# Early stages in bf16 with GpSimd casts, copies moved between engines, and the exponential in halves

**Profile.** One profiled execution on the slowest core, in us unless ns is written; L12 is line 12 of the kernel. 1 busy time (PEld: TensorE's weight loads), 2 busy tenths in 40 slices (PEclk: granted clock), 3 DMA queues, 4 the chain that ended last, 5 costly groups with the idle time before them and its releaser, 6 DMA issues.

```text
span 2230.6 us, 21381 instructions; the slowest of 8 cores (2197.4 to 2230.6 us)
## 1 busy us (share of the span) xinstructions
PE 1909.5 (86%) x8904; PEld 929.0 (42%) x8904; DVE 242.3 (11%) x455; ACT 609.5 (27%) x596; POOL 129.3 (6%) x207
## 2 busy tenths in 40 slices
PE   4567999888883159999999999999997979979796
PEld 4562446343342124444444444444443434434342
DVE  3440000000003830000000000000000010010101
ACT  1214124556556621111111111111113222222120
POOL 0000000000001210000000000000000000010101
PEclk8766998778886569999999999999998999989898
DMA  6520013000002422222222222222223121131301
GB/s 196 170 95 0 1 48 123 1 0 1 1 1 109 156 94 76 76 76 76 76 76 76 76 76 76 76 76 76 76 76 104 38 80 62 37 101 40 102 24 57
DMA packets 42803, 154.90 MB, mean 69 GB/s; under 512 B 6229, under 2 KB 6614, under 8 KB 37334
## 3 DMA queue, kind: packets, MB, share of 16 engines
q0 software_dynamic: 23984, 84.00, 11.2%
q1 hardware_dynamic: 18726, 69.55, 9.7%
HBM read 103.29 MB, written 16.78 MB: 54 GB/s over the span
## 4 chain that ended last, share of the span: by engine, by line
PE 81%; ACT 7%; DVE 4%; DMA 4%; issue 3%; POOL 0%; SPq 0%; DVEq 0%; ACTq 0%; POOLq 0%
PE PS L942 20%; PE PS L957 19%; PE PS L1082 18%; PE PS L468 5%; PE PS L553 3%; PE PS L319 3%; PE PS L568 3%; DMA out<-arena 2%; ACT arena L597 1%; PE PS L617 1%; PE PS L518 1%; PE PS L590 1%; PE PS L584 1%; PE PS L506 1%; ACT arena L445 1%
## 5 line engine op out<-in xcount | busy, mean ns | idle before, releaser
L1082 PE MATMUL PS<-arena 128*128 128x512 bf16 x1956 | 450.2, 385 | 50.0 <-DVE arena L1021 41.2
L942 PE MATMUL PS<-arena 128*128 128x512 bf16 x2048 | 455.3, 381 | 5.3 <-DMA arena<-wu 5.3
L957 PE MATMUL PS<-arena 128*128 128x512 bf16 x1984 | 438.7, 379 | 0.0
L1082 PEld LDWEIGHTS PS<-arena 128*128 128x128 bf16 x1956 | 193.1, 99 | 291.9 <-issue 68.6
L942 PEld LDWEIGHTS PS<-arena 128*128 128x128 bf16 x2048 | 201.2, 98 | 248.8 <-issue 9.3
L957 PEld LDWEIGHTS PS<-arena 128*128 128x128 bf16 x1984 | 193.9, 98 | 234.3
L966 ACT ACTIVATE arena<-PS,sgc_s 128x1024 bf16<-128x1024 f32 x64 | 71.4, 1116 | 735.4 <-PE PS L951 735.4
L1049 ACT ACTIVATE arena<-arena 128x2048 bf16<-128x2048 int8 x64 | 121.8, 1910 | 345.1 <-PE PS L1071 336.0
L597 ACT ACTIVATE arena<-PS 128x1024 bf16<-128x1024 f32 x128 | 129.4, 1025 | 68.8 <-PE PS L584 68.8
L974 DVE TENSOR_TENSOR arena<-arena 128x1024 bf16<-128x1024 bf16 x64 | 44.3, 693 | 851.4 <-ACT arena L969 851.4
L468 PE MATMUL PS<-arena 128*128 128x512 bf16 x496 | 124.9, 409 | 8.2 <-ACT arena L445 8.2
(11 more groups left out here) (108 smaller groups left out, 1066.1 us busy)
## 6 DMA issues: line engine op xcount, KB each, us to landing
arena<-wg POOLq DMA_DIRECT2D x64, 512.0 KB, 3.5
arena<-wu POOLq DMA_DIRECT2D x64, 512.0 KB, 4.2
arena<-win SPq DMA_DIRECT2D x16, 1024.0 KB, 6.0
arena<-x SPq DMA_DIRECT2D x16, 1024.0 KB, 8.1
arena<-wd SPq DMA_DIRECT2D x64, 256.0 KB, 2.6
arena<-patT SPq DMA_DIRECT2D x16, 512.0 KB, 3.6
x1sp<-arena SPq DMA_DIRECT2D x8, 1024.0 KB, 4.3
arena<-x1sp POOLq DMA_DIRECT2D x32, 256.0 KB, 5.2
```

Source lines behind the costliest of these rows:

```text
L942: En.matmul(PG[:, half * 512:half * 512 + 512], wgb[:, hc * 128:(hc + 1) * 128], x1nT3[:, hc, half * 512:half * 512 + 512], start=(hc == 0 ...
L957: En.matmul(PU2[:, half * 512:half * 512 + 512], wub[:, hc * 128:(hc + 1) * 128], x1nT3[:, hc, half * 512:half * 512 + 512], start=(hc == ...
L1082: En.matmul(PS[:, j * 512:(j + 1) * 512], fuse3[:, ic, j * 128:(j + 1) * 128], wdb[:, c * 512:(c + 1) * 512], start=(ic == 0), stop=(ic == ...
```

**Starting point.**

- time, two runs: 2221.16 and 2286.03 us, median 2253.6 us
- the profiled execution: time, span of its slowest core: 2232.24 us, 2230.6 us
- granted TensorE clock of that core, mean over the span: 0.889 of full speed
- busy: TensorE, ScalarE, VectorE, GpSimd: 86%, 27%, 11%, 6% of the span
- fold stage / pattern stage, by the chain of waits: first fold at 20.18 us, stage over by 176.71 / 312.67 to 387.41 us
- 1024 KB of `W_in`, 512 KB of patterns: issue to landing: 6.0 us, 3.6 us (medians)
- VectorE copy of one fold half out of PSUM (32 of them): 1225 ns each, 39.2 us in all

**Reference program.**

```python
# x: (2, 4096, 2048); H = 16 heads, D = 128, M = 1024 stored patterns
n  = layernorm(x)
q  = (rms_norm(n, norm_query_w) @ W_in.T).reshape(B, S, H, D) @ W_q.T
k  = stored_patterns @ W_k.T
v  = stored_patterns @ W_v.T
p  = softmax(einsum('bshd,hmd->bhsm', q * sigmoid(beta), k))
a  = einsum('bhsm,hmd->bshd', p, v).reshape(B, S, H * D)
x  = x + (rms_norm(a, norm_retrieved_w) + n)
y  = layernorm(x)
g  = silu((y @ w_gate) * s_gate) * ((y @ w_up) * s_up)     # int8 weights, 8192 wide
out = x + (g @ w_down) * s_down
```

**Change tried.** Four parts:

- Fold and pattern stage: the loaded float32 tiles are cast to bf16 by GpSimd into buffers of their own, and the matmuls take bf16 on both sides. The next load into a float32 buffer waits for the cast, not for the matmuls. The three float32 copies of the small matrices go.
- The fold's results are copied out of PSUM by ScalarE instead of VectorE.
- Three 128x1 operations of each block's normalisation move from ScalarE to VectorE.
- Attention: the 1024-wide exponential becomes two of 512, and the score matmuls of the tile after next wait for halves. The copies of sums and values at a head's end move from ScalarE to VectorE.

```diff
         def emit_fold(h):
+            winb = bfv(O_WIN[h % 2], 2048)
             winf = f32v(O_WINF[h % 2], 2048)
-            wait(Rt, sW[h % 2], win_ld[h])
+            wait(Rg, sW[h % 2], win_ld[h])
+            if h >= 2:
+                wait(Rg, cT, fold_mm_val[h - 2])
+            tcv = cG.tick()
+            Rg(lambda En, winb=winb, winf=winf:
+               En.tensor_copy(winb, winf).then_inc(cG.h, 1))
+            win_cv[h] = tcv
+            if h + 2 < H:
+                win_load(h + 2)
+            wait(Rt, cG, tcv)
...
                 if h >= 1:
-                    wait(Rt, cV, fold_evac_val[h - 1][hf])
+                    wait(Rt, cS, fold_evac_val[h - 1][hf])
...
-                                     winf[:, ec * 128:(ec + 1) * 128],
-                                     wqT32[:], start=True, stop=True).then_inc(cT.h, 1))
+                                     winb[:, ec * 128:(ec + 1) * 128],
+                                     wqT[:], start=True, stop=True).then_inc(cT.h, 1))
...
-                Rv(lambda En, d=dst3, s=src3, hf=hf:
-                   En.tensor_copy(d[:, hf * 8:hf * 8 + 8, :],
-                                  s[:, hf * 8:hf * 8 + 8, :]).then_inc(cV.h, 1))
+                Rs(lambda En, d=dst3, s=src3, hf=hf:
+                   En.activation(d[:, hf * 8:hf * 8 + 8, :],
+                                 s[:, hf * 8:hf * 8 + 8, :], AF.Copy).then_inc(cS.h, 1))
...
         for k in range(NT + 2):
             if 0 <= k - 1 < NT:
                 B_S2(k - 1)
+                B_V1b(k - 1)
+                B_S2b(k - 1)
                 B_T1(k - 1)
...
+            patf = f32v(O_PATF[h % 2], 1024)
...
             if h >= 2:
-                wait(Ry, cT, e_mm_val[h - 2])
-            dma(Ry, sW[h % 2], pat, patT_d[h])
+                wait(Ry, cG, pat_cv[h - 2])
+            dma(Ry, sW[h % 2], patf, patT_d[h])
...
+            Rg(lambda En, pat=pat, patf=patf:
+               En.tensor_copy(pat, patf).then_inc(cG.h, 1))
+            pat_cv[h] = tcv
+            wait(Rt, cG, tcv)
...
+                for half in range(2):
+                    wait(Rs, cT, t1h[half])
+                    t2 = cS.tick()
+                    Rs(lambda En, mc=mc, half=half, psb=psb:
+                       En.activation(eT[:, mc * 1024 + half * 512:mc * 1024 + half * 512 + 512],
+                                     psb[:, half * 512:half * 512 + 512],
+                                     AF.Exp).then_inc(cS.h, 1))
+                    eh[half] = t2
+                exp_halves.append(eh)
+                exp_vals.append(eh[1])
...
-            Rs(lambda En: En.activation(srow[:], PSS[0:1, :], AF.Copy).then_inc(cS.h, 1))
-            t5 = cS.tick()
-            Rs(lambda En, usb=usb: En.activation(usb, PU, AF.Copy).then_inc(cS.h, 1))
+            Rv(lambda En: En.tensor_copy(srow[:], PSS[0:1, :]).then_inc(cV.h, 1))
+            t5 = cV.tick()
+            Rv(lambda En, usb=usb: En.tensor_copy(usb, PU).then_inc(cV.h, 1))
```

More of the change, by code:

```diff
@@ L80, in _build_nc @@
         wvT = ctx.enter_context(nc.sbuf_tensor("wvT_s", [128, 128], BF16))
-        wqT32 = ctx.enter_context(nc.sbuf_tensor("wqT32_s", [128, 128], F32))
-        wkT32 = ctx.enter_context(nc.sbuf_tensor("wkT32_s", [128, 128], F32))
-        wvT32 = ctx.enter_context(nc.sbuf_tensor("wvT32_s", [128, 128], F32))
         nqw = ctx.enter_context(nc.sbuf_tensor("nqw_s", [128, EC], F32))
@@ L247, in _build_nc @@
         dma(Rg, dG, wvT[:], wvT_d)
-        dma(Ry, dC, wqT32[:], wqT_d)
-        dma(Ry, dC, wkT32[:], wkT_d)
-        dma(Ry, dC, wvT32[:], wvT_d)
         dc_consts = dC.n
@@ L289, in _build_nc @@
         fold_evac_val = [None] * H
+        win_cv = [None] * H
         win_ld = [None] * H
@@ L295, in win_load @@
             if h >= 2:
-                wait(Ry, cT, fold_mm_val[h - 2])
+                wait(Ry, cG, win_cv[h - 2])
             dma(Ry, sW[h % 2], winf, win_d[h])
@@ L311, in emit_fold @@
                     if ec8 == 7:
-                        Rt(lambda En, winf=winf, ec=ec:
+                        Rt(lambda En, winb=winb, ec=ec:
                            En.matmul(PF[:, ec * 128:(ec + 1) * 128],
-                                     winf[:, ec * 128:(ec + 1) * 128],
-                                     wqT32[:], start=True, stop=True).then_inc(cT.h, 1))
+                                     winb[:, ec * 128:(ec + 1) * 128],
+                                     wqT[:], start=True, stop=True).then_inc(cT.h, 1))
                     else:
                         cT.n -= 1
-                        Rt(lambda En, winf=winf, ec=ec:
+                        Rt(lambda En, winb=winb, ec=ec:
                            En.matmul(PF[:, ec * 128:(ec + 1) * 128],
-                                     winf[:, ec * 128:(ec + 1) * 128],
-                                     wqT32[:], start=True, stop=True))
+                                     winb[:, ec * 128:(ec + 1) * 128],
+                                     wqT[:], start=True, stop=True))
                 if hf == 1:
                     fold_mm_val[h] = t1
[L324 to L327, removed]
-                Rv(lambda En, d=dst3, s=src3, hf=hf:
-                   En.tensor_copy(d[:, hf * 8:hf * 8 + 8, :],
-                                  s[:, hf * 8:hf * 8 + 8, :]).then_inc(cV.h, 1))
+                wait(Rs, cT, t1)
+                t2 = cS.tick()
+                Rs(lambda En, d=dst3, s=src3, hf=hf:
+                   En.activation(d[:, hf * 8:hf * 8 + 8, :],
+                                 s[:, hf * 8:hf * 8 + 8, :], AF.Copy).then_inc(cS.h, 1))
                 if fold_evac_val[h] is None:
@@ L371, in B_S2 @@
         def B_S2(j):
-            xt = f32v(O_XT[j % 3], 2048)
-            nqs = bfv(O_NQS[j % 2], 2048)
             W = 32 + j * 16
@@ L379, in B_S2, with B_V1b, B_S2b @@
                                        wrk[:, W + 8:W + 9]).then_inc(ss.h, 1))
[L380 to L387, removed]
+            b_sqrt_val[j] = t
+        def B_V1b(j):
+            W = 32 + j * 16
+            wait(Rv, ss, b_sqrt_val[j])
+            chain2_val[j] = VC(
+                lambda En, W=W: En.tensor_mul(wrk[:, W + 11:W + 12], wrk[:, W + 10:W + 11],
+                                              wrk[:, W + 13:W + 14]),
+                lambda En, j=j, W=W: En.tensor_mul(bbs[:, j:j + 1], wrk[:, W + 9:W + 10],
+                                                   wrk[:, W + 13:W + 14]),
+                lambda En, j=j, W=W: En.tensor_scalar(a1s[:, j:j + 1], wrk[:, W + 9:W + 10],
+                                                      1.0, None, ALU.add),
+                final=cV)
+        def B_S2b(j):
+            xt = f32v(O_XT[j % 3], 2048)
+            nqs = bfv(O_NQS[j % 2], 2048)
+            W = 32 + j * 16
+            wait(Rs, cV, chain2_val[j])
             if j >= 2:
@@ L423, in _build_nc @@
         b_ld_val = [None] * NT
+        b_sqrt_val = [None] * NT
+        chain2_val = [None] * NT
         win_ld[0], win_ld[1] = pre_win_ld
@@ L485, in _build_nc @@
         e_evac_val = [None] * H
+        pat_cv = [None] * H
         for h in range(H):
-            pat = f32v(O_PATF[h % 2], 1024)
+            pat = bfv(O_PAT[h % 2], 1024)
+            patf = f32v(O_PATF[h % 2], 1024)
             PK = PS[:, (h % 2) * 1024:(h % 2) * 1024 + 1024]
@@ L490, in _build_nc @@
             if h >= 2:
-                wait(Ry, cT, e_mm_val[h - 2])
-            dma(Ry, sW[h % 2], pat, patT_d[h])
+                wait(Ry, cG, pat_cv[h - 2])
+            dma(Ry, sW[h % 2], patf, patT_d[h])
             ldv = sW[h % 2].n
-            wait(Rt, sW[h % 2], ldv)
+            wait(Rg, sW[h % 2], ldv)
+            if h >= 2:
+                wait(Rg, cT, e_mm_val[h - 2])
+            tcv = cG.tick()
+            Rg(lambda En, pat=pat, patf=patf:
+               En.tensor_copy(pat, patf).then_inc(cG.h, 1))
+            pat_cv[h] = tcv
+            wait(Rt, cG, tcv)
             if h >= 2:
@@ L500, in _build_nc @@
                     Rt(lambda En, pat=pat, half=half, PK=PK:
-                       En.matmul(PK[:, half * 512:half * 512 + 512], wkT32[:],
+                       En.matmul(PK[:, half * 512:half * 512 + 512], wkT[:],
                                  pat[:, half * 512:half * 512 + 512], start=True,
@@ L514, in _build_nc @@
                        En.matmul(PV[:, mc * 128:(mc + 1) * 128], pat[:, mc * 128:(mc + 1) * 128],
-                                 wvT32[:], start=True, stop=True).then_inc(cT.h, 1))
+                                 wvT[:], start=True, stop=True).then_inc(cT.h, 1))
                 else:
@@ L518, in _build_nc @@
                        En.matmul(PV[:, mc * 128:(mc + 1) * 128], pat[:, mc * 128:(mc + 1) * 128],
-                                 wvT32[:], start=True, stop=True))
+                                 wvT[:], start=True, stop=True))
             e_mm_val[h] = t1
@@ L539, in _build_nc @@
         exp_vals = []
+        exp_halves = []
         uevac_val = [None] * H
```

(32 more changed lines are left out.)

**Effect.** The edit saved 4.7% of the run time.

| | before | after |
|---|---|---|
| time, median of all executions | 2257.0 us (10) | 2118.5 us (11) |
| ratio of the comparable runs, 95% interval | | 0.953 (0.951 to 0.955) |
| profiled execution: time, span | 2232.24, 2230.6 us | 2115.08, 2113.5 us |

In some executions of either kernel the cores of one die run at a lower clock throughout; the ratio leaves those out. The others took 2215 to 2228 us before and 2114 to 2120 us after, about 104 us less.

The account below looks back on a forecast made before the run. The fold stage was taken as bound by a ring of waits, then by loads after the change. From 2230.6 us, minus 45 (fold), minus 18 (pattern), plus 6 (attention) gave 2173.6 us of span, 2174 us of time; range 2135 to 2218.

Parts of the forecast that it names:

- The fold stage's ring: Fold stage: a ring of waits, not an engine, bounds a 20.3 us pass; ScalarE and matmuls alone would allow 11 to 12.
- The load rate: Fold stage: 3 MB a pass at 210 to 250 GB/s takes 13 to 15 us; eight passes save about 45 us.
- The ceiling in the same sentence: Fold stage loads: 175 GB/s at a DMA share of 0.58 puts full use at about 300 GB/s.
- The pattern stage: Pattern stage: 4.24 us a head becomes load plus cast over two buffers, 3.0 to 3.4 us; about 18 us saved.
- the cast, guessed at 2.4 us: Pattern stage: GpSimd cast of 2.4 us beside a 3.6 us load, giving 3.0 us a head; 3.4 with 3183 ns.
- Attention: Attention stage: a small loss, 0.4 us a head, 6 us; two exponentials of 512 take 1.22 us instead of 1.03.
- The loss at a head's end: Attention, end of each head: TensorE waits for VectorE's slower copy; part of the 0.4 us a head.
- The way to another end: Fold loads stay near 175 GB/s, gaining only 15 us; ScalarE in attention loses 26 us; ends at about 2229 us.

**Why the prediction had the direction right and half the size.**

It started from the slowest core's span of 2230.6 us and foretold 2174, 57 us less; that core's span became 2113.5, 117 us less, and the undisturbed runs gained about 104. The time of 2118.5 us lies below the range of 2135 to 2218. By the medians of the cores the change gained 47 us more than foretold: 24.5 in the fold stage, 7.3 in the pattern stage, 14.7 in attention, nothing to speak of in the rest.

**The main cause.** The fold stage, which ended at 178.8 us, ends at 109.3. It was slow because VectorE's instruction order put the statistics of the next block behind four copies that wait for the folds, while the transposes ahead of the next folds wait for those statistics. The chain of waits before shows them there (start us, length us, what): VectorE's last copy, here as issue, the statistics, and the first of the square roots that the normalisation needs.

```profile
102.50 1.08 issue
103.58 1.87 DVE wrk_s L355 x3
...
108.11 0.20 ACT wrk_s L376
```

Moving that one line ahead of the folds in the kernel before, with everything else left, ended the stage at 111.3 us; an estimated 6 of these 67 us come from a higher granted clock (0.92 to 0.95 instead of 0.66 to 0.69). The change reached nearly the same at a clock of 0.68, by giving the copies to ScalarE and making the matmuls short. Neither is needed: with the copies on VectorE and the statistics first, the stage ended at 109.5 us with bf16. The Trainium skill (TensorE: Matmul & The Clock Gate, section "Architectural detail: the array is 16× 32×32, not 1× 128×128") says that VectorE and ScalarE take their instructions strictly in order. The traces agree: a reorder in VectorE's list, with the same work, is worth 67 us in the kernel before, and 35 us with bf16 matmuls.

**The fold stage's ring: right.** The prediction named it, transposes, fold halves, copies, statistics, normalisation, and put the ring without the statistics at 11 to 12 us a pass; it took 10.6.

**The load rate: the step that failed.** The prediction held that a pass "loads 3 MB" at 210 to 250 GB/s and so takes 13 to 15 us, which cut the gain to 45 us. Measured were 69.5 us gained, and loads at 295 to 339 GB/s from 10 to 80 us, at a DMA share of 0.88 to 1.00; 3 MB in a pass of 10.6 us are 297 GB/s. The 175 GB/s from which it started was no limit. In the fold stage before, the queue that issues the loads waited 125.9 us, in 14 waits, for fold matmuls to free a buffer:

```profile
SPq L202 <- PE PS L313: 125.9, 14, 15.4
```

It was the rate of the ring, read as that of the loads. The ceiling in the same sentence, 175 / 0.58, about 300 GB/s, was the better figure: by it a pass loads in 10.5 us, and the ring of 11 to 12 us would have been the bound.

**What in the change does it: not seen.** The prediction took shorter matmuls and freed VectorE together. With float32 matmuls put back alone the fold stage ended at 136.2 us on the die at the higher clock, with VectorE's copies put back alone at 144.5; that looks like two causes that add. It isn't: each of the two kernels keeps a ring of its own, one through float32 halves and the next block's square roots behind copies on ScalarE, one through statistics behind copies on VectorE. With the statistics first, bf16 matmuls change the stage by 1.8 us (111.3 to 109.5). The third part of the change, the three 128x1 operations moved to VectorE, was not put back alone. The chains show 1.7 us from the first square root to the normalisation with it and 0.9 before (108.11 to 108.99), so by an estimate from them it costs the ring 0.8 us a pass.

**The pattern stage: right mechanism, too small.** Foretold were 18 us, measured 25.3. The stage goes by load and cast, as foretold, but the term of the new time was too long: a head takes 2.76 us from one to the next, where 3.0 to 3.4 were foretold, against 4.27 before (read as 4.24). It came that near by two errors that partly cancel: the cast, guessed at 2.4 us, takes 1.04, and the load, taken as 3.6 us, takes 4.3 in the changed kernel. Here the change's bf16 tiles do count: with the reorder alone and float32 patterns, the stage took 71.4 us instead of 50.2.

**Attention: wrong sign.** A loss of 6 us was foretold (0.4 us a head, without a working), the stage gained 8.7. About 5 of these are the change's own: with the old attention stage put back alone, the stage took 295.2 us instead of 289.9 and the kernel 2127.2 us. The rest is not settled. The step that failed is that two halves take twice 610 ns, 1.22 us, in the place of one exponential of 1.03. Each takes 598 ns, but two take 1.08 us from the first start to the last end: they overlap by 0.12 us. And the sum left out that the first half need not wait for the second score matmul: both halves are done 1.56 us after the first score matmul begins, where the one exponential was done after 1.71. So the sums can follow earlier, and a tile takes six matmuls' time, 1.29 us instead of 1.36. The Trainium skill (ScalarE: Activation LUTs, section "What ACT_TABLE_LOAD costs") says that ScalarE operations issued back to back overlap by about 93 ns. The trace shows 2 x 598 - 1080 = 116 ns. An estimate by that page, twice (186 + 0.833 x 512) ns less 93, would have been 1.13 us. The loss at a head's end was there, about 0.2 us a head, since VectorE's copy of the sums takes 1211 ns where ScalarE's took 1013.

**The query projection: left out.** The change doesn't touch it, but the slowest core gained 7.6 us there, the median core 2.7: on that core every full group of 31 matmuls took 6.69 us, where the first five had taken 8.14 before, at a granted clock of 0.81. The clock granted there differs from core to core. With the reorder alone, two cores spent 147 us in it at a granted clock of 0.79 to 0.84 and ended the kernel at 2156.6 and 2162.6 us, the other six at 2130 to 2156. What set the clock of those two cores, no run here shows.

**The way to another end** (loads that stay near 175 GB/s, and a ScalarE near full that costs 26 us in attention) did not come: 295 to 339 GB/s, and 8.7 us gained. ScalarE was not near full in attention: one exponential of 1.02 us stood in each 1.36 us of the old stage.

**What to carry to other kernels.**

When a ring of short steps runs through an engine that takes its instructions in order, first ask what in that engine's list stands behind a wait without needing it: one line moved was worth nearly as much in this stage (67 us) as casts, new buffers and another engine for the copies (69.5). Two parts that each give half when tried alone need not be two causes; take away the suspected wait from the kernel before, by itself. And a transfer rate seen while the issuing queue waits for buffers says nothing of what the loads can do; nor does a mean over a stretch that takes in their start and end.

**What the runs showed of the hardware.**

- Two exponentials of 128x512 from PSUM, back to back on ScalarE: 598 ns each, 1.08 us together; one of 128x1024: 1025 ns. Splitting an operation in two cost ScalarE only about 0.06 us here.
- GpSimd cast 128x2048 float32 to bf16 in 1893 ns and 128x1024 in 1040 ns, while its two-input addition of 128x1024 takes 3180 ns.
- Eight fold matmuls of 128x128 (seven and the last, from the chains of waits): in float32 1.78 us at a granted clock of 1.00 and 2.14 at 0.81, in bf16 0.87 us at 0.50, the lower of the clock's two levels. The 1.78 and the 0.87 stand at different clocks and are not the ratio of the two types.
- Loads of 1 MB tiles with all eight cores loading: 295 to 339 GB/s on a core, at a DMA share of 0.88 to 1.00.
- Granted clocks between the two levels are held by single cores: in one execution two cores of a die spent the query projection at 0.79 to 0.84, while the other two of that die had 0.98 to 1.00.
